# Routed experts behind a shared block: slot-table writes, first transposing transfer and gather distance

## What was changed

The 48 slot-table writes are issued one behind the other, with no wait for units of the shared block between them. The first transposing transfer waits for the last weight piece that passes through staging place 5 (piece 71), not for the last of all (piece 72). A gather is issued seven tiles ahead of the scatter that follows it on POOL, not five. The loop on POOL has 11 turns in both kernels, and seven scatters follow it; with five ahead, two gathers stand between those.

```diff
-WRITES_FROM = 82
...
             for n in range(NT):
-                if n:
-                    pool.wait_ge(ff_p, WRITES_FROM + n)
                 slot_writes(pool, 2 * n, 2 * n + 2)
...
             if t == 0:
-                low_done(sp, SPLITS - 1)
+                low_done(sp, max(q for q in range(SPLITS) if PLACES[q] == 5))
...
-            ahead = 5
+            ahead = 7
```

## What the kernel has to compute

```python
h = tok(x, ...)                            # 8 x 256 x 512, from a state-space kernel
h = concatenate([h, txt], axis=1)          # 8 x 384 x 512: 3072 rows
h = h + attn(layernorm(h), ...)
h = h + ffn(layernorm(h), ...)

def ffn(h):
    scores = softmax(h @ gate_weight.T)                  # 8 experts
    topk_w, topk_i = group_limited_topk(scores)          # 2 experts for each row
    g = einsum('th,nfh->ntf', h, gate_w)                 # f = 352, h = 512
    u = einsum('th,nfh->ntf', h, up_w)
    e = einsum('ntf,nhf->nth', silu(g) * u, down_w)
    routed = einsum('nth,tn->th', e, wmat)               # wmat: topk_w at topk_i
    shared = silu(h @ sh_gate_w.T) * (h @ sh_up_w.T) @ sh_down_w.T
    return routed + shared
```

## The kernel as it stood

| | us |
|---|---|
| time, median of 3 runs | 815.42 (811.95 to 816.84) |
| span of the profiled execution | 812.3 |
| PE busy | 737.1 (91%) |
| DVE busy | 492.1 (61%) |
| POOL busy | 348.4 (43%) |
| ACT busy | 313.7 (39%) |

### Its profile

One profiled execution on the slowest core, in us unless ns is written; L12 is line 12 of the kernel. 1 busy time (PEld: TensorE's weight loads), 2 busy tenths in 40 slices (PEclk: granted clock), 3 DMA queues, 4 the chain that ended last, 5 costly groups with the idle time before them and its releaser, 6 DMA issues.

```text
span 812.3 us, 18233 instructions
## 1 busy us (share of the span) xinstructions
PE 737.1 (91%) x6299; PEld 457.5 (56%) x6300; DVE 492.1 (61%) x946; ACT 313.7 (39%) x611; POOL 348.4 (43%) x375
## 2 busy tenths in 40 slices
PE   0098898989999999999999979999999999999995
PEld 0088886754564646555454545656565666666552
DVE  7999478869675748568754425554444444444443
ACT  6977344362351524353333313332323232323231
POOL 2279663111640213100377634555545454555433
PEclk9999999999999999999999989999999999999998
DMA  7266481240821253965515286978968767686754
GB/s 289 59 180 125 86 294 36 79 116 1 211 62 58 72 141 99 234 148 162 144 52 165 53 209 141 178 128 141 141 135 124 147 121 147 129 137 130 126 94 60
DMA packets 124795, 104.67 MB, mean 129 GB/s; under 512 B 92896, under 2 KB 93024, under 8 KB 124096
## 3 DMA queue, kind: packets, MB, share of 16 engines
q1 hardware_dynamic: 96960, 46.26, 25.1%
q0 software_dynamic: 15248, 33.73, 22.1%
q10 hardware_dynamic: 12528, 23.86, 10.5%
HBM read 48.46 MB, written 28.15 MB: 94 GB/s over the span
## 4 chain that ended last, share of the span: by engine, by line
PE 76%; DVE 11%; DMA 5%; issue 4%; ACT 2%; POOL 1%; POOLq 0%; ACTq 0%; DVEq 0%
PE PS L2334 11%; PE PS L2335 11%; PE PS L2336 11%; PE PS L1264 9%; PE PS L1266 9%; PE PS L1265 9%; PE PS L726 6%; DMA out_dram<-work 2%; PE PS L2357 2%; PE PS L885 1%; PE PS L1481 1%; PE PS L1419 1%; DVE work L927 1%; DVE big L1629 1%; DVE work L1634 1%
## 5 line engine op out<-in xcount | busy, mean ns | idle before, releaser
L2334 PE MATMUL PS<-big,work 128*128 x493 | 166.1, 337 | 5.7 <-DMA work<-big 3.8
L2335 PE MATMUL PS<-big,work 128*128 x493 | 166.1, 337 | 0.0
L2336 PE MATMUL PS<-big,work 128*128 x493 | 166.0, 337 | 0.0
L2506 POOL DMA_INDIRECT out_dram<-work x55 | 87.3, 1588 | 113.5 <-DMA out_dram<-work 71.9
L2399 ACT ACTIVATE work<-PS 128x768 f16<-128x768 f16 x55 | 44.6, 811 | 164.1 <-PE PS L2357 161.0
L2448 DVE SCALAR_TENSOR_TENSOR work<-work 128x352 f16<-128x352 f32 x55 | 32.2, 585 | 88.6 <-ACT work L2406 88.6
L1884 POOL DMA_INDIRECT slots_dram<-work x48 | 48.9, 1020 | 79.8 <-DVE work L2250 61.4
L2490 POOL DMA_INDIRECT big<-x_dram,work x55 | 56.4, 1026 | 45.9 <-POOL work L2487 44.8
L2334 PEld LDWEIGHTS PS<-big,work 128*128 128x128 f16 x493 | 48.5, 98 | 40.9 <-issue 7.3
L2336 PEld LDWEIGHTS PS<-big,work 128*128 128x128 f16 x493 | 48.5, 98 | 36.3
L2335 PEld LDWEIGHTS PS<-big,work 128*128 128x128 f16 x493 | 48.4, 98 | 33.6
(11 more groups left out here) (296 smaller groups left out, 1617.4 us busy)
## 6 DMA issues: line engine op xcount, KB each, us to landing
big<-in_weights ACTq DMA_DIRECT2D x33, 272.0 KB, 3.3
work<-in_weights ACTq DMA_DIRECT2D x31, 272.0 KB, 3.1
x_dram<-big SPq DMA_DIRECT2D x24, 256.0 KB, 3.1
out_dram<-big SPq DMA_DIRECT2D x24, 256.0 KB, 2.9
work<-in_shared ACTq DMA_DIRECT2D x20, 256.0 KB, 4.5
work<-big POOLq DMA_DIRECT2D x5, 512.0 KB, 5.7
big<-big SPq DMA_DIRECT2D x4, 384.0 KB, 4.7
big<-in_shared SPq DMA_DIRECT2D x1, 1280.0 KB, 13.1
```

Of the source, the lines that this page charges most:

```text
L2334: pe.matmul(out, x_high, w_high, start=start, stop=False)
L2335: pe.matmul(out, x_high, w_low, start=False, stop=False)
L2336: return pe.matmul(out, x_low, w_high, start=False, stop=stop)
L2506: pool.indirect_dma_start(out_d, bass.IndirectOffsetOnAxis(ap=S_NUM[u][:, 0:1], axis=0), YO[u], None, compute_op=ALU.add).then_inc(s_add[u ...
```

## A guess before measuring

PE, nearly always busy, was taken to set the end, so only its idle time and clock could be won. Terms of 3.8 + 2.5 + 1.6 us gave 7.9 at most, counted as 7.4: 808 us, range 803.5 to 812.5.

## On the chip

Faster: a run takes 1.2% less time than it did.

| | before | after |
|---|---|---|
| time, median | 814.0 us (811.95 to 816.84, 4 runs) | 806.35 us (804.45 to 807.87, 4 runs) |
| span of the profiled execution | 812.3 us | 802.6 us |
| end of the shared block on PE, in that span | 470.84 us | 469.04 us |
| from there to the end | 341.46 us | 333.56 us |

The kernel before has one execution more here than in the table ahead of the change. The medians differ by 7.65 us, a quotient of 0.9906; the ratio estimated from the single executions is 0.988, with a 95% interval of 0.9843 to 0.9917. Timed once more beside 13 runs of the kernel before, the changed kernel took 806.12 us against 813.82 us, a ratio of 0.9901 (0.9869 to 0.9934), 7.7 us between the medians.

The account below looks back on a forecast made before the run.

Parts of the forecast that it names:

- The writes are bound by their own issue: POOL's 48 slot-table writes: 43 follow after 0.30 us, four waited 5.3 us; removing those waits moves the chain up about 4.1 us.
- The hole of 3.8 us closes: PE's wait for the first transposed tile, after the shared block: the chain moving up 4.1 us removes all 3.8 us.
- The way to no gain that was named: At the hand-over, closer transfers land later, the hole and low clock stay, only the end wins: 814 us.
- The narrower wait of the first transfer: First transposing transfer: keeps the last weight piece from becoming the new limit; alone it would bring nothing.
- Behind the hole the clock is low: PE's first six groups of three passes take 5.18 us instead of 2.7; with the hole gone, another 2.5 us gained.
- Seven tiles ahead takes away the 1.6 us wait for the last tile: Near the end: last gather issued inside POOL's loop, PE's 1.6 us wait goes; the end scatters may take back part.
- The sum: Whole change: 3.8 + 2.5 + 1.6 = 7.9 us at most, counted as 7.4 us.

## Looking back

### Why the prediction was right, and which term was off

The time was forecast at 808 us, between 803.5 and 812.5, and measured at 806.35; the gain was forecast at 7.4 us and measured at 7.65 between the medians, and 7.7 when timed again. Whether it is above 1%, which had a chance of 0.36, is not settled: the ratios are 0.988 and 0.9901, and both intervals reach over 0.99. Its main cause is the earlier slot table. Without waits for units of the shared block between them, the 48 writes end 3.8 us earlier against PE's work, and with them come the table's load, the first gather and the first transposing transfer. PE's idle time between the shared block and the first routed tile (the hole, below) fell from 3.76 to 0.39 us, and its clock no longer dropped behind it. With the waits between the writes put back alone, the idle time was 3.48 us again, the granted clock was back at 0.50 for 2.6 us, and the kernel took 810.87 us against 813.06 us before (ratio 0.9976, 0.995 to 1.0002), where the whole change gives 0.988 to 0.990.

Point by point, by the stretch from the end of the shared block to the end, which went from 341.46 to 333.56 us:

- **The writes are bound by their own issue, and taking out four waits moves the chain up by about 4.1 us.** Right: 3.8 us were measured. The pauses between writes are now all 0.30 us, 14.3 us for 47. The table's load behind them took 2.17 us (2.31 before). The Trainium skill, "DMA: Bandwidth & Descriptors", section "Anatomy of one DMA — SWDGE (gpsimd) path", puts the fixed cost of a transfer that POOL issues at about 2.0 us and says that completion, not set-up, is most of it. The trace agrees with the size; how the time divides, no run here shows.
- **The hole of 3.8 us closes.** Right to 0.4 us: it is 0.39 us in one profile of the changed kernel and none in the other. The way to no gain that was named, transfers that land later, took about 0.5 us of the 3.8: the gather took 3.90 us against 3.48, the transposing transfer 4.54 against 4.29, and the table's load 0.14 less.
- **The narrower wait of the first transfer brings nothing alone, but keeps the last weight piece from becoming the limit.** Right in its second half, by the profile: with only that wait put back, the hole was 1.23 us and the stretch 2.2 us longer; the time, 807.26 us, lies too close to 806.35 to show it. The first half, the narrow wait in the kernel before, was not run.
- **Behind the hole the clock is low, and closing it gives 2.5 us.** The mechanism was right. With the hole filled by matmuls of no use, everything else left late, the granted clock stayed at 1.00 where it had been 0.51, and PE issued 36 matmuls in 5.18 us instead of 18. The Trainium skill, "TensorE: Matmul & The Clock Gate", section "What's actually happening", says that the gate follows how busy the array has been recently. The trace agrees, with 0.51 after 3.76 us of idle time and 1.00 after 1.23 us. The size is less sure: a profile with the old waits between the writes lost 1.4 us in this way and not 2.5, and the filled kernel, 2.2 us shorter in its profile, was not faster when timed (ratio 1.0005, 0.9979 to 1.0032). The 2.5 us come from one profile of the kernel before whose mean granted clock, 0.986, is below that of all 39 later executions of it (mean 0.9908). Ten executions of the changed kernel had 0.9938, and the difference of 0.0030 over 812 us makes 2.4 us at full clock: an estimate that takes in low clock elsewhere in the execution, and in the hole, where it costs nothing.
- **Seven tiles ahead takes away the 1.6 us wait for the last tile.** This is the term that was credited to the wrong part. The wait is gone, but it nearly goes without seven ahead: with five ahead and the rest of the change kept, it was 0.5 us in one profile and not listed in the other, since the last gather then comes earlier with everything else (305.4 us after the end of the shared block, 313.0 before, 7.7 us earlier, while the hole and the low clock account for no more than 3.8 + 2.5 us; the rest was not traced). It also goes with seven ahead and the old waits between the writes, so either part is enough. Timed together, five ahead took 806.57 us and seven ahead 806.12 us, a difference inside both intervals. By the profiles, then, the earlier hand-over took nearly all of this term too; the times alone do not exclude the 1.6 us that were credited to seven ahead.

The sum stands: 7.9 us at most was forecast, 7.9 us were measured in the stretch. That the two agree to a tenth is luck. The measured sum is made of 3.4 us for the hole (3.8 forecast), 2.5 for the clock, 1.6 for the wait for the last tile, and 0.7 in the tiles between, where nothing was expected, less 0.3 ahead of the third tile. Of the 0.7 us, 0.2 are a pause of PE ahead of a tile near 767 us that is gone; the rest was not traced. In the first pair of profiles 1.8 us lie ahead of the routed tiles and come from no part of the change: the second profile of the changed kernel reached that point at 470.61 us, the first at 469.04, the kernel before at 470.84.

What PE waits for ahead of the third tile can be read from the trace, though the profile names a DVE multiplication that this wait does not ask for. The tile's rows had landed long before (in the changed kernel at 472.94 us, PE went on at 477.85), and so had the results that PE asks for. What lasts is PE's own read of the number that says where the tile's weights lie (`value_load`, a TENSOR_LOAD in the trace), which starts when the matmuls ahead of it do. It took 0.32 us before and 0.59 and 0.91 us in the two profiles of the changed kernel, where PE waited 0.37, 0.64 and 0.96 us; the same holds for every other run, up to 1.09 us for the read and 1.14 us for the wait. Left open is what makes this read longer in some executions.

### What to carry to other kernels

Where one stage hands over to the next, follow the chain of waits back from the hole to the first pace that nothing needs, here a wait put between writes that their own issue had already spaced; loosen it and then look for the next limit close behind, as the last weight piece was. Price a hole with the slow clock behind it, but take that part as a range. And two parts of a change that shorten the same late chain need not add: run each without the other before giving both their full worth.

### What the runs showed of the hardware that was not expected

POOL stood still for 7.1 to 8.0 us at the `drain` behind its loop, in all eight profiles, whether or not a gather followed. These are the lines of POOL's timeline at that place, before:

```profile
771.46 1.00 POOL L2490 DMA_INDIRECT big<-x_dram,work  x1 [0.82 <-POOL work L2487]
779.72 0.19 POOL L2497 COPY work<-work 128x2 uint32<-128x2 uint32 x1 [7.27 <-issue]
```

After:

```profile
759.62 1.59 POOL L2503 DMA_INDIRECT out_dram<-work  x1 [2.09 <-DMA out_dram<-work]
769.08 0.19 POOL L2494 COPY work<-work 128x2 uint32<-128x2 uint32 x1 [7.87 <-issue]
```

With five ahead the gather of the last tile comes behind this pause; with seven that gather is issued ahead of it. What fills the pause was not tried.

A hole of 3.48 us left PE at the lower clock for 2.6 us, and one of 3.76 us for about 5 us; after 1.23 us it stayed full. Each is one execution.
